# Turned score rows and reordered loads in a graph attention block, and a propagation in three parts of the sum, on one core

## The chip, the cores and the metric

The kernel runs on one core of one Trainium2 chip. The metric is the time on the device in microseconds (us) for one launch. Times of whole runs and the time of the profiled execution are given apart; the span is the time from the first to the last instruction in the profile.

## The reference

Two graph layers and two dense layers over x, 3125 nodes by 1024, with about 53,000 edges, each added to x:

```python
edge_index = jnp.stack([src, dst])
x = x + _L0_gnn_ref(_layernorm(x), edge_index, W, att_src, att_dst, bias)
x = x + _L0_ffn_ref(_layernorm(x)[None], W_r, W_k, W_v, mu_r, mu_k)[0]
x = x + _L1_gnn_ref(_layernorm(x), edge_index, W, b)
x = x + _L1_ffn_ref(_layernorm(x)[None], W, b, logits, u)[0]
```

What the change touches are the first and the third:

```python
# _L0_gnn_ref: graph attention, 4 heads of 256 columns
xp = (x @ W).reshape(N, H, C)
a_src = jnp.einsum('nhc,hc->nh', xp, att_src)
a_dst = jnp.einsum('nhc,hc->nh', xp, att_dst)
e = leaky_relu(a_src[src] + a_dst[dst], 0.2)
alpha = softmax of e over the edges of each dst
out = relu(segment_sum(xp[src] * alpha, dst) + bias)

# _L1_gnn_ref: graph convolution
h = x @ W.T + b
deg_inv_sqrt = deg ** (-0.5)
out = segment_sum(deg_inv_sqrt[row] * deg_inv_sqrt[col] * h[col], row)
```

## The kernel before

The 3125 nodes are NB = 25 tiles of P = 125 rows. D = 1024 columns are two halves of HALF = 512 or four heads of C = 256. Every matmul with weights is made of three, since both operands are split into a rounded part and the rest ("hi" and "lo"). Each engine has its own instruction list, written out by hand; semaphores count what is done. SP issues all loads and stores, in one order, on one queue. Helper `rows_dma` (L56, L57) writes each as two transfers. The stages of `program` follow one another, each closed by `sem.end_stage()`:

- `gat` from 0 to about 1900 us. A dense matrix of edge counts (u16, 3125 by 3125, in DRAM as `counts`) is built beside the projection of x. It begins as the identity (`store_eye`, in parts of EYE_PARTS tiles, SP's list). The ends of the edges are loaded in tiles (`load_ends`, L837), compared on DVE with the help of TensorE (`spread`, L1419), and GpSimd adds the edges to the counts with indirect DMAs (L1397). The projection of a tile is 48 matmuls (`project_tile`, L1438). ACT evicts it (L986, L990), DVE sums the scores of the tile into `sc` (L1085), SP stores xp (`store_xp`) and writes the source scores as rows into DRAM (`store_scores`, L845 to L849), where a row per head is then read back, broadcast over all partitions (`load_row`).
- The attention proper starts when all of this is there. It goes over 50 visits (`VISITS`) of a pair of heads and a block of 125 target nodes, each visit of two units, one per head. A unit takes scores and counts to weights on DVE and ACT (L1255, L1287, L1012, L1302, L1018, L1309), transposes them on TensorE (L1462) and multiplies them with xp of the head (L1474). Visits that share a pair of heads form runs; RUN_FIRST = [0, 7, 19, 28, 35, 40, 44, 48] are their first visits. At the start of a run SP loads xp for the two new heads, 2.8 MB each (`load_xp`). In iteration v, SP's list has in this order: `load_xp` of the second head if a run begins at v; `load_counts(v + 2)`; score rows of the next run if it begins at v + 2; `store_x1(v - 1)`; `load_rest(v + 1)` (x of the next visit); `load_xp` of the first head of the run that begins at v + 1. `cnt` has three buffers and `load_counts(v)` waits until visit v - 3 has been weighed.
- `mix_chain` (to 3184 us) has four passes over all tiles, the last of which, G, makes h, the input of the propagation, and stores it. Weights are in two alternating sets, `w_hi` and `w_lo`.
- `propagate` (to 3846 us) computes x3 = x2 + dinv * (counts @ h). For each half of the columns, g = 0 and 1, all 25 tiles of h are loaded in five pieces, rounded by ACT (L2072) into `hh` and the rest by DVE (L2118) into `hl`. Then block by block of 125 target nodes the counts against all 25 tiles (683.6 + 79.3 KB in pieces of 250 B) are loaded, rounded (L2082), their rest made (L2093), and 25 + 25 matmuls go into one PSUM bank (L2132). 25 more with the rest of the counts are jumped over (`pe.If`) unless a count is large. DVE adds x2 and SP stores a block of 512 columns. Most blocks run in a loop of the engines (`Fori`); the last three of each half are written out (`passes`).
- `Expert` (to 4192 us), untouched.

Of the kernel before, what the change touches and what calls it, by code (L numbers as in the profile page):

```python
# [20 lines left out]
F32 = mybir.dt.float32  # L21
F32R = mybir.dt.float32r
# [455 lines left out]
NC = 8  # L478
# [3 lines left out]
class Block2:  # L482


    def __init__(self, g, i, k):
        self.g, self.i, self.k = g, i + k // 2 if k >= 2 else i, k % 2

    def next(self):
        return Block2(self.g, self.i, self.k + 1)

    def blocks(self):
        return self.g * NB + (self.i * 2 + (self.k + 1))

    def slots(self, j):
        return self.g * (2 * NB) + (self.i * 4 + (2 * self.k + j + 1))

    def chunks(self, j, c):
        return self.g * (2 * NB * NC) + (self.i * (4 * NC) + ((2 * self.k + j) * NC + c + 1))

    def use(self):  # L500

        return self.g * ((NB + 1) // 2 if self.k == 0 else NB // 2) + (self.i + 1)

    def index(self, scale, plus=0):

        return self.i * (2 * scale) + (self.k * scale + plus)


def passes(eng, number, start, body):

    for g in range(number):
        start(g)
        with eng.Fori(0, (NB - SEEN) // 2) as i:
            for k in range(2):
                body(Block2(g, i, k), SEEN)
        for left in reversed(range(SEEN)):
            b = NB - 1 - left
            body(Block2(g, b // 2, b % 2), left)


# [21 lines left out]
EYE_PARTS = [5, 4, 4, 4, 4, 4]  # L542
# [39 lines left out]
def gat(nc, sem, ident, x, w, att_src, att_dst, bias, src, dst, ends, lows, xp, score_rows, counts, x1, dinv, many):  # L582
    with ExitStack() as keep, ExitStack() as memory:
# [12 lines left out]
        together = sb("together", [1, 1], I32)  # L596

# [152 lines left out]
        sc_out = [own("sc_out0"), own("sc_out1")]  # L750
# [50 lines left out]

        def chunk_no(u, c):
            return u * NC + c + 1

        with nc.Block() as block:
            @block.sync
            def _(sp):
# [43 lines left out]
                load_x(0)  # L851
                edges(src_i, src)
                edges(dst_i, dst)
                for c in range(KC):
                    load_w(c)
                    if c in (1, 3):
                        load_x((c + 1) // 2)
                sp.wait_ge(ends_made, 4)
                store_ends(0, dst_r)
                store_ends(1, src_r)  # L860
                sp.wait_ge(low_made, 2)
                with nc.allow_non_contiguous_dma(reason="a column becomes a row"):
                    sp.dma_start(lows.rearrange("e (c r) -> r e c", c=4), low[:, :, :]).then_inc(low_stored, 16)
                sp.wait_ge(eye_set, 2)
                store_eye(0)
                sp.wait_ge(low_stored, 16)
                sp.dma_start(low_b[:, :, :], lows[:, 0:EG].partition_broadcast(NB)).then_inc(low_in, 16)
                store_eye(1)
                sp.wait_ge(w_lo_made, KC)
                sp.wait_ge(ends_stored, 64)  # L870
                load_ends(0)
                load_ends(1)
                sp.wait_ge(keys_made, 4)
                for i, att in enumerate((att_src, att_dst)):
                    rows_dma(sp, att_sb[:, i, :], att.rearrange("h c -> (h c)").partition_broadcast(P), att_in)
# [1425 lines left out]
```

## Time and profile before

| | us |
|---|---|
| three runs | 4226.61, 4221.48, 4209.48 |
| median of the runs | 4221.48 |
| profiled execution | 4193.82 |
| its span | 4192.1 |
| TensorE busy | 3880.7 |
| DVE busy | 2558.8 |
| ACT busy | 1385.6 |
| GpSimd busy | 1232.2 |

Engines are named PE (TensorE matmul), PEld (its weight load, which overlaps PE), DVE, ACT, POOL (GpSimd) and SP; SPq is SP issuing DMAs. PEclk is the granted clock of TensorE as a share of full speed. In rows of instructions, "a <- b" is the output and the input by the program's names, and a bracket at the end gives the idle time of the engine ahead of the row and what ended it. In rows of waits, "A <- B: total, times, longest" says that A waited for B. A matmul's duration in a row overlaps that of the next; the distance of two starts says what one costs.

### The profile page before, as it was taken

The page shows a single profiled execution, that of the slowest core. Times are in us where ns is not written, and L with a number is a line of the kernel's source. Part 1 is how long each engine was busy: PE and PEld are TensorE (multiplying, and loading weights), DVE is VectorE, ACT ScalarE, POOL GpSimd, SP SyncE. Part 2 cuts the span into 40 slices and gives each one's busy share as a digit, 9 for nine tenths or more (in the row PEclk, how much of TensorE's full clock was granted, in tenths as well). Part 3 has the DMA queues.
Part 4 walks back from the last instruction along what each step waited for, and adds up shares of the span by engine and source line. Part 5 has one row for each costly group of instructions (what it writes and reads, how often), then busy time and mean ns, then how long its engine had stood idle before and what let it go on. Part 6 is the DMA issues. An engine that isn't in the chain of part 4 may idle for free. (4 is left out here: it accounts for less than half of the span.)

```text
span 4192.1 us, 50977 instructions
## 1 busy us (share of the span) xinstructions
PE 3880.7 (93%) x18567; PEld 3195.5 (76%) x18567; DVE 2558.8 (61%) x3687; ACT 1385.6 (33%) x1419; POOL 1232.2 (29%) x539
## 2 busy tenths in 40 slices
PE   5999599999999999994999999999996997997999
PEld 3666488888888888884888888888884775785787
DVE  6999698898998978884664442333443333332554
ACT  1111365666666666662222211110002222222100
POOL 0466697997898971000000000000000000000000
PEclk7999799999999999997999999999997998998999
DMA  8666636227236465553665544664225667664222
GB/s 250 102 72 61 116 66 124 45 47 142 50 70 111 80 119 126 125 126 112 196 190 152 157 138 130 192 184 133 88 81 119 111 112 135 112 112 111 84 88 69
DMA packets 526977, 486.40 MB, mean 116 GB/s; under 512 B 373634, under 2 KB 423936, under 8 KB 524766
## 3 DMA queue, kind: packets, MB, share of 16 engines
q1 hardware_dynamic: 349966, 482.53, 47.3%
q0 software_dynamic: 176800, 1.07, 4.8%
q8 instruction: 131, 2.15, 0.2%
q14 instruction: 80, 0.66, 0.1%
HBM read 334.41 MB, written 135.33 MB: 112 GB/s over the span
## 5 line engine op out<-in xcount | busy, mean ns | idle before, releaser
L1397 POOL DMA_INDIRECT counts<-gat_add,gat_cell x425 | 1176.2, 2768 | 416.5 <-issue 260.1
L1474 PE MATMUL gat_acc<-gat_xp,gat_flipped 125*125 125x257 f32 x5000 | 1232.5, 384 | 3.7 <-DMA gat_xp<-xp 3.1
L1474 PEld LDWEIGHTS gat_acc<-gat_xp,gat_flipped 125*125 125x125 f32 x5000 | 887.1, 190 | 108.6 <-issue 2.5
L1959 PE MATMUL chain_acc<-chain_w_hi,chain_x_hi 128*125 128x512 f32 x1600 | 643.0, 402 | 16.1 <-DVE chain_w_lo L1835 16.1
L1959 PE MATMUL chain_acc<-chain_w_lo,chain_x_hi 128*125 128x512 f32 x1600 | 633.6, 396 | 0.0
L1959 PE MATMUL chain_acc<-chain_w_hi,chain_x_lo 128*125 128x512 f32 x1600 | 632.2, 395 | 0.0
L1024 ACT ACTIVATE gat_flipped<-gat_turned 125x375 f32<-125x375 f32 (+1 forms) x800 | 372.2, 493 | 516.9 <-PE gat_turned L1462 516.7
L1462 PEld LDWEIGHTS gat_turned<-ident,gat_wt 125*125 125x125 f32 x2500 | 401.7, 191 | 141.6 <-DVE gat_wt L1309 50.2
L1840 DVE TENSOR_TENSOR chain_x_lo<-chain_flat,chain_x_hi 128x1000 fp32r<-128x1000 f32 x100 | 120.0, 1200 | 624.0 <-ACT chain_x_hi L1745 624.0
L1462 PE MATMUL gat_turned<-ident,gat_wt 125*125 125x125 f32 x2500 | 407.9, 275 | 89.8 <-DVE gat_wt L1309 89.8
L1302 DVE SCALAR_TENSOR_TENSOR gat_wt<-gat_wt 125x3125 f32<-125x3125 f32 x100 | 341.5, 3415 | 77.7 <-ACT gat_wt L1012 75.8
L1915 POOL TENSOR_TENSOR chain_rstd<-chain_var,chain_minus_half 125x1 f32<-125x1 f32 x50 | 29.2, 584 | 1204.5 <-DVE chain_var L1788 1204.5
L2132 PE MATMUL prop_acc<-prop_hh,prop_c_hi 125*125 125x512 f32 x1250 | 311.0, 405 | 65.7 <-ACT prop_hh L2072 63.5
L1959 PEld LDWEIGHTS chain_acc<-chain_w_hi,chain_x_hi 128*125 128x125 f32 x1600 | 298.4, 187 | 87.9 <-DVE chain_w_lo L1835 18.7
L1959 PEld LDWEIGHTS chain_acc<-chain_w_hi,chain_x_lo 128*125 128x125 f32 x1600 | 299.7, 187 | 74.8
L1309 DVE TENSOR_TENSOR gat_wt<-gat_wt,gat_cnt 125x1625 f32<-125x1625 f32 x200 | 350.5, 1795 | 6.4 <-ACT gat_wt L1018 6.4
L1959 PEld LDWEIGHTS chain_acc<-chain_w_lo,chain_x_hi 128*125 128x125 f32 x1600 | 299.0, 187 | 69.3
L1287 DVE CUSTOM_DVE_ANT_0 gat_wt<-gat_srow,gat_gone 125x3125 f32<-125x3125 f32 x100 | 341.2, 3412 | 7.6 <-DMA gat_srow<-score_rows 1.3
L2132 PEld LDWEIGHTS prop_acc<-prop_hh,prop_c_hi 125*125 125x125 f32 x1250 | 237.6, 191 | 131.2 <-ACT prop_hh L2072 38.7
L444 POOL TENSOR_TENSOR exp_x_rstd<-exp_x_var,exp_x_minus_half 125x1 f32<-125x1 f32 x25 | 13.4, 537 | 997.7 <-DVE exp_x_var L426 997.7
L2132 PE MATMUL prop_acc<-prop_hl,prop_c_hi 125*125 125x512 f32 x1250 | 300.6, 397 | 0.0
L1012 ACT ACTIVATE gat_wt<-gat_wt,gat_sc 125x3125 f32<-125x3125 f32 x100 | 289.2, 2892 | 29.8 <-DVE gat_top L1287 29.8
(172 smaller groups left out, 4390.0 us busy)
## 6 DMA issues: line engine op xcount, KB each, us to landing
gat_cnt<-counts SPq DMA_DIRECT2D x50, 683.6 KB
prop_cnt<-counts SPq DMA_DIRECT2D x50, 683.6 KB
chain_xc<-x SPq DMA_DIRECT2D x50, 448.0 KB
gat_xp<-xp SPq DMA_DIRECT2D x15, 1456.0 KB
gat_xp<-xp SPq DMA_DIRECT2D x15, 1344.0 KB
gat_srow<-score_rows SPq DMA_DIRECT2D x14, 1367.2 KB
counts<-gat_eye SPq DMA_DIRECT2D x5, 2735.2 KB
gat_x<-in_x SPq DMA_DIRECT2D x25, 448.0 KB
```

The source lines that it names most:

```text
L1012: nc.scalar.activation(wt[:, u % 4, :], wt[:, u % 4, :], ACT.Identity, bias=sc[:, b, HEADS + 2 * g + j:HEADS + 2 * g + j + 1]).then_inc(sc ...
L1024: nc.scalar.activation(flipped[:, c % BUFS, 0:CHUNKS[c], :], turned[0:P, c % BUFS, 0:CHUNKS[c], 0:P], ACT.Copy).then_inc(chunk_flipped, 1)
L1287: nc.vector.tensor_tensor_reduce(out=wt[:, s, :], in0=srow[:, j, :], in1=gone[:, :], scale=1.0, scalar=-3.4e38, op0=ALU.add, op1=ALU.max, ...
L1302: nc.vector.scalar_tensor_tensor(out=rows, in0=rows, scalar=SLOPE, in1=rows, op0=ALU.mult, op1=ALU.max).then_inc(leaky_made, 1)
L1309: nc.vector.tensor_tensor(rows, rows, cnt[:, (u // 2) % 3, b0 * P:b1 * P], ALU.mult).then_inc(weighted, 1)
L1397: nc.gpsimd.indirect_dma_start(counts, bass.IndirectOffsetOnAxis(cell[:, q:q + 1], 0), add[:, q:q + 1], None, compute_op=ALU.add).then_inc ...
L1462: last = nc.tensor.transpose(turned[0:P, c % BUFS, b - START[c], 0:P], wt[:, u % 4, b * P:(b + 1) * P], ident[0:P, 0:P])
L1474: last = nc.tensor.matmul(acc[0:P, j, 0:C + 1], flipped[:, c % BUFS, b - START[c], :], xps[j][:, b, :], start=(b == 0), stop=(b == NB - 1))
L1840: nc.vector.tensor_tensor(x_lo[:, s % 2, :, :], flat[:, :, 0:P], x_hi[:, s % 2, :, :].bitcast(F32), ALU.subtract).then_inc(x_lo_made, 1)
L1915: nc.gpsimd.tensor_tensor(rstd[:, b, :], var[:, b, :], minus_half[:, :], ALU.pow).then_inc(rstd_made, 1)
L1959: last = nc.tensor.matmul(acc[0:P, b, span], left[:, b, c, :], right[:, p % 2, c, span], start=(c == 0 and m == 0), stop=(c == KC - 1 and ...
L2132: done = nc.tensor.matmul(acc[0:P, blk.k, :], c[:, blk.k, b, :], h[:, b, :], start=first and b == 0, stop=last and b == NB - 1)
```

## The change

It has these parts.

- **Score rows.** TensorE transposes the four source scores of a tile (`turn_scores`), after matmul 30 of the tile two later, into a spare place of the PSUM tile `flat`; ACT copies them to `rows_sb` (`copy_scores`); SP stores four rows of 500 B. Before, a column was written out as a row, in pieces of 4 B. `turn_flat(t)` waits also for the copy of tile t - 3. TensorE waits for all copies before the attention begins.
- **Identity and ends.** EYE_PARTS goes from 5, 4, ... to 3, 5, 5, ..., and the second part is stored after the first two loads of ends.
- **End of the projection.** The first counts and the early score rows (22 tiles) are loaded inside the last iteration, before the last stores of scores and xp. DVE's wait for the stores of xp moves from before its first step of the attention to its first `finish`.
- **Run boundaries.** Counts for the visit two after the first of a run aren't loaded after the second head's xp, but one iteration earlier, between `load_rest` and the load of the first head's xp.
- **Shared buffer.** One set of chain weights lies in `region`, which outlives the chain. In pass G, ACT and DVE write the rounded part and the rest of the first eight tiles of h straight into it (`round_h`, `rest_h`).
- **Propagation.** `spread_nodes` takes the place of `propagate`. The sum over the 25 tiles of h is cut into three parts of 8, 9 and 8 tiles, and the columns aren't cut. A tour is one block of 125 target nodes in one part: 2 x 2 x 8 (or 9) matmuls, 75 tours in all. The first part adds x2 and writes x3; the next two read x3 and write it again. Counts are read once, x three times. Tiles 8 to 24 of h are loaded one every second tour, into the other buffer of two. All is written out, without loops; the matmuls of the rest of the counts are still jumped over in each tour.

```diff
-EYE_PARTS = [5, 4, 4, 4, 4, 4]
+EYE_PARTS = [3, 5, 5, 4, 4, 4]
...
                 def store_scores(t):
-                    sp.wait_ge(scored, t + 1)
-                    with nc.allow_non_contiguous_dma(reason="a column becomes a row"):
-                        sp.dma_start(score_rows[:, t * P:(t + 1) * P].rearrange("h p -> p h"), sc[:, t, 0:HEADS]
-                                     ).then_inc(sc_out[0 if t < EARLY_ROWS else 1], 16)
+                    sp.wait_ge(scores_copied, t + 1)
+                    sp.dma_start(score_rows[:, t * P:(t + 1) * P], rows_sb[:, t % 3, :]).then_inc(sc_out[t % 3], 16)
...
-                store_eye(1)
                 sp.wait_ge(w_lo_made, KC)
                 sp.wait_ge(ends_stored, 64)
                 load_ends(0)
                 load_ends(1)
+                store_eye(1)
...
                         store_xp(t - 1)
-                        store_scores(t - 1)
+                    if t >= 3:
+                        store_scores(t - 3)
+                    if t == NB - 1:
+                        load_counts(0)
+                        scores_stored(sp, EARLY_ROWS)
+                        for j in range(2):
+                            load_row(0, j, 0, EARLY_ROWS * P)
                     if t + 2 < TILES_E:
                         load_ends(t + 2)
...
+                store_scores(NB - 3)
+                store_xp(NB - 1)
+                store_scores(NB - 2)
                 store_scores(NB - 1)
-                store_xp(NB - 1)
-                sp.wait_ge(sc_out[1], 16 * (NB - EARLY_ROWS))
+                scores_stored(sp, NB)
...
-                    if v + 2 < NV:
+                    if v + 2 < NV and v not in RUN_FIRST[1:]:
                         load_counts(v + 2)
...
                     if v + 1 in RUN_FIRST[1:]:
+                        if v + 3 < NV:
+                            load_counts(v + 3)
                         load_xp(RUN_OF[v + 1], 0)
...
+                def copy_scores(t):
+                    act.wait_ge(scores_turned, t + 1)
+                    reach(act, sc_out[t % 3], 16 * (t // 3))
+                    place = score_place(t)
+                    nc.scalar.activation(rows_sb[:, t % 3, :], flat[0:HEADS, place, 0:P], ACT.Copy).then_inc(scores_copied, 1)
...
                         deviation(t + 3)
+                    if t >= 2:
+                        copy_scores(t - 2)
                     evict(t)
...
                     reach(pe, x_lo_made, t)
+                    reach(pe, scores_copied, t - 3)
...
+                def turn_scores(t):
+                    pe.wait_ge(scored, t + 1)
+                    pe.wait_ge(x_lo_made, min(t + 4, NB))
+                    reach(pe, scores_copied, t)
+                    nc.tensor.transpose(flat[0:HEADS, score_place(t), 0:P], sc[:, t, 0:HEADS], ident[0:P, 0:P]
+                                        ).then_inc(scores_turned, 1)
...
                                 number += 1
+                                if number == 30 and t >= 2:
+                                    turn_scores(t - 2)
...
+                def round_h(s):
+                    act.wait_ge(finished, s - V_PASS * NB + 1)
+                    nc.scalar.activation(even_hi[0:P, s - G_PASS * NB, :], out_sb[:, s % 2, :], ACT.Copy).then_inc(h_hi_made, 1)
...
+                        if 2 <= t < FIRST + 2:
+                            dve.wait_ge(h_hi_made, t - 1)
...
+SPANS = [(0, 8), (8, 17), (17, 25)]
...
+                def load_counts(n):
+                    reach(sp, c_lo_made, n - 2)
+                    rows_dma(sp, cnt[:, n % 3, 0:width(n), :], counts3[:, first:last, b * P:(b + 1) * P], cnt_in[n % 3])
...
+                def load_x(n):
+                    reach(sp, finished, n - 2)
+                    if part > 0:
+                        stored(sp, n - NB)
+                    rows_dma(sp, xin[:, n % 3, :], (x2 if part == 0 else x3)[b * P:(b + 1) * P], x_in[n % 3])
...
+                for n in range(TOURS):
+                    load_counts(n + 3)
+                    for q in tiles_of(n + 2):
+                        load_tile(q)
+                    load_x(n + 2)
+                    if n >= 1:
+                        store(n - 1)
...
+                def product(n, c, tiles, first=False, last=False):
+                    for half in range(D // HALF):
+                        span = slice(half * HALF, (half + 1) * HALF)
+                        for i in range(width(n)):
+                            done = nc.tensor.matmul(acc[0:P, n % 2, span], c[:, n % 2, i, :], tiles[:, i, span],
+                                                    start=first and i == 0, stop=last and i == width(n) - 1)
+                    return done
...
+                for n in range(TOURS):
+                    part, b = place(n)
+                    pe.wait_ge(c_lo_made, n + 1)
+                    reach(pe, finished, n - 1)
+                    if b == 0 and part > 0:
+                        pe.wait_ge(h_lo_made, SPANS[part][1] - FIRST)
+                    product(n, c_hi, hs_hi[part], first=True)
                     with pe.If(large > 0):
+                        product(n, c_lo, hs_hi[part])
+                    product(n, c_hi, hs_lo[part], last=True).then_inc(multiplied, 1)
```

## Rows read from the trace of the kernel before

**Rows 1.** The page, busy time: us, share of the span, instructions.

```profile
PE 3880.7 (93%) x18567; PEld 3195.5 (76%) x18567; DVE 2558.8 (61%) x3687; ACT 1385.6 (33%) x1419; POOL 1232.2 (29%) x539
```

**Rows 2.** TensorE's waits over the whole span: total us, times, longest.

```profile
PE gat_turned L1462 <- DVE gat_wt L1309: 89.8, 8, 42.5
PE prop_acc L2132 <- ACT prop_hh L2072: 63.5, 10, 21.7
...
PE gat_rows_ps L1419 <- DMA gat_ends_sb<-ends: 27.6, 2, 24.7
...
PE gat_acc L1474 <- DMA gat_xp<-xp: 3.1, 3, 1.9
```

**Rows 3.** Timeline of SP's queue, 36 to 62 us: start, length, what.

```profile
38.41 0.57 SPq L56 DMA_DIRECT2D counts<-gat_eye  x1
...
40.45 5.14 SPq L837 DMA_DIRECT2D gat_ends_sb<-ends  x4
```

**Rows 4.** Windows: busy us by engine (instructions), PEclk, DMA share, GB/s.

```profile
40.00:60.00 20.00, 0.00 (x0) 0.00 (x0) 1.31 (x8) 0.00 (x0) 0.00 (x0) 0.50 0.91 284
200.00:300.00 100.00, 98.10 (x400) 67.17 (x399) 98.47 (x446) 14.68 (x28) 58.18 (x30) 1.00 0.61 72
3000.00:3100.00 100.00, 100.00 (x467) 81.13 (x466) 37.49 (x57) 8.05 (x8) 6.55 (x18) 1.00 0.29 91
```

**Rows 5.** Timeline of all engines, 440 to 486 us (start, length).

```profile
465.21 0.08 DVE L1333 MEMSET gat_xp<- 125x25 f32 x1 [20.57 <-DMA xp<-gat_xp_o]
...
467.63 3.42 DVE L1287 CUSTOM_DVE_ANT_0 gat_wt<-gat_srow,gat_gone 125x3125 f32<-125x3125 f32 x1 [1.31 <-DMA gat_srow<-score_rows]
...
483.12 3.06 PE L1462 MATMUL gat_turned<-ident,gat_wt 125*125 125x125 f32 x13 [42.48 <-DVE gat_wt L1309]
```

**Rows 6.** Timeline of SP's queue, 425 to 470 us.

```profile
436.47 0.32 SPq L56 DMA_DIRECT2D gat_srow<-score_rows  x1
...
464.27 0.31 SPq L56 DMA_DIRECT2D gat_srow<-score_rows  x1
```

**Rows 7.** DVE's waits, 500 to 2060 us.

```profile
DVE gat_gone L1255 <- DMA gat_cnt<-counts: 77.3, 6, 14.7
```

**Rows 8.** Timeline of SP's queue, 630 to 760 us.

```profile
635.67 0.35 SPq L56 DMA_DIRECT2D gat_xin<-in_x  x1
...
662.85 0.36 SPq L56 DMA_DIRECT2D gat_xin<-in_x  x1
...
692.64 1.39 SPq L56 DMA_DIRECT2D gat_cnt<-counts  x1
...
754.53 0.35 SPq L56 DMA_DIRECT2D gat_xin<-in_x  x1
```

**Rows 9.** TensorE's waits, 700 to 900 us.

```profile
PE gat_turned L1462 <- DVE gat_wt L1309: 8.1, 1, 8.1
```

**Rows 10.** Timeline of TensorE, 3184 to 3245 us.

```profile
3206.26 2.47 PE L2132 MATMUL prop_acc<-prop_hh,prop_c_hi 125*125 125x512 f32 x5 [21.70 <-ACT prop_hh L2072]
```

**Rows 11.** Timeline of all engines, 3184 to 3260 us.

```profile
3198.73 2.81 ACT L2082 ACTIVATE prop_c_hi<-prop_cnt 125x3125 fp32r<-125x3125 uint16 x1 [35.41 <-DMA prop_cnt<-counts]
3201.64 3.42 DVE L2093 TENSOR_TENSOR prop_c_lo<-prop_cnt,prop_c_hi 125x3125 fp32r<-125x3125 uint16 x1 [15.77 <-ACT prop_c_hi L2082]
```

**Rows 12.** Timeline of TensorE, 3250 to 3280 us.

```profile
3254.03 5.95 PE L2132 MATMUL prop_acc<-prop_hh,prop_c_hi 125*125 125x512 f32 x25
...
3277.25 2.94 PE L2132 MATMUL prop_acc<-prop_hh,prop_c_hi 125*125 125x512 f32 x12
```

**Rows 13.** Timeline of TensorE, 3827 to 3856 us.

```profile
3834.35 5.94 PE L2132 MATMUL prop_acc<-prop_hh,prop_c_hi 125*125 125x512 f32 x25
3840.13 5.99 PE L2132 MATMUL prop_acc<-prop_hl,prop_c_hi 125*125 125x512 f32 x25
```

**Rows 14.** DMA queues, 3300 to 3480 us: packets, MB, share of 16 engines.

```profile
q1 hardware_dynamic: 52517, 19.99, 62.6%
```

**Rows 15.** DMA queues, 2700 to 2800 us.

```profile
q1 hardware_dynamic: 5659, 18.98, 65.8%
```

More of the change, by code:

```diff
@@ L479 @@
 SEEN = 3
[L482 to L518, printed above, removed]
 WG = 2
@@ L749, in gat @@
         scored = own("scored")
-        sc_out = [own("sc_out0"), own("sc_out1")]
+        scores_turned = own("scores_turned")
+        scores_copied = own("scores_copied")
+        sc_out = [own(f"sc_out{b}") for b in range(3)]
         rows_in = [own("rows_in0"), own("rows_in1")]
@@ L1998, in propagate @@
+        cnt = sb("cnt", [P, 3, WIDEST, P], U16)
+        c_hi = sb("c_hi", [P, 2, WIDEST, P], F32R)
+        c_lo = sb("c_lo", [P, 2, WIDEST, P], F32R)
+        xin = sb("xin", [P, 3, D], F32)
+        out_sb = sb("out", [P, 2, D], F32)
+        acc = ctx.enter_context(nc.psum_tensor("spread_acc", [128, 2, D], F32))
+        h_in = [own(f"h_in{b}") for b in range(3)]
         h_hi_made = own("h_hi_made")
         h_lo_made = own("h_lo_made")
-        held = own("held")
-        cnt_in = [own("cnt_in0"), own("cnt_in1")]
@@ new lines, in place, with width, tile_round, tiles_of @@
+        def place(n):
+            return divmod(n, NB)
+        def width(n):
+            first, last = SPANS[n // NB]
+            return last - first
+        def tile_round(q):
+            return 1 + 2 * q if FIRST + q < SPANS[1][1] else NB + 2 + 2 * (FIRST + q - SPANS[2][0])
+        def tiles_of(n):
+            return [q for q in range(NB - FIRST) if tile_round(q) == n]
+        def tile_place(q):
+            part = 1 if FIRST + q < SPANS[1][1] else 2
+            return part, FIRST + q - SPANS[part][0]
@@ L2059, in _ @@
-                begin(0)
-                passes(sp, 2, start, body)
-                for b in range(2):
-                    sp.wait_ge(x3_out[b], ROWS_SEM * (1 + 2 * ((NB + 1 - b) // 2)))
+                def load_counts(n):
+                    if n >= TOURS:
+                        return
+                    part, b = place(n)
+                    first, last = SPANS[part]
+                    reach(sp, c_lo_made, n - 2)
+                    rows_dma(sp, cnt[:, n % 3, 0:width(n), :], counts3[:, first:last, b * P:(b + 1) * P], cnt_in[n % 3])
@@ new lines, in finish @@
+                def finish(n):
+                    part, b = place(n)
+                    dve.wait_ge(multiplied, n + 1)
+                    dve.wait_ge(x_in[n % 3], ROWS_SEM * (n // 3 + 1))
+                    if n >= 2:
+                        stored(dve, n - 2)
+                    nc.vector.scalar_tensor_tensor(out=out_sb[:, n % 2, :], in0=acc[0:P, n % 2, :], scalar=dinv[:, b:b + 1],
+                                                   in1=xin[:, n % 3, :], op0=ALU.mult, op1=ALU.add).then_inc(finished, 1)
@@ L2140, in body @@
+                for n in range(TOURS):
+                    part, b = place(n)
+                    pe.wait_ge(c_lo_made, n + 1)
[3 more added lines that the diff above has]
+                    product(n, c_hi, hs_hi[part], first=True)
                     with pe.If(large > 0):
-                        part(blk, c_lo, hh, h_hi_made)
-                    part(blk, c_hi, hl, h_lo_made, last=True).then_inc(multiplied, 1)
```

322 lines of the change are left out of this document (154 added, 168 removed).

## The prediction

> **What bounds the kernel now.** I read the page's table of busy time first: TensorE is busy 93% of the 4192.1 us span, every other engine 61% or less [rows 1]. So the time is TensorE's work plus its pauses, and the change leaves the number of large matmuls as it was. The waits of TensorE, in the second view, are therefore the list of what can be won: 89.8 us for the weighed scores of the attention, 63.5 us for the rounded tiles of h in the propagation, 27.6 us for the edge ends in the projection, 3.1 us for loads of xp [rows 2]. I then went to the timeline at each and asked which transfer or step came last, and to the windows for how full DVE and the DMA engines are there.
>
> **1. Loads of the edge ends (order of the identity copies).** SP issues the second identity copy at 38.41 and the ends only at 40.45 [rows 3]; in 40 to 60 us TensorE does nothing, the DMA engines are 91% busy and move 284 GB/s [rows 4]. It is a full queue served in order: TensorE waited 24.7 us for those ends [rows 2]. Before the change nine tiles of the identity (two parts, 5 + 4) stand ahead of the ends, each 125 x 3125 x 2 B = 0.78 MB; after it three do. Six tiles less are 4.69 MB, at 284 GB/s 16.5 us. Not all of it comes through: the edge comparison also needs a broadcast load and SP's own issue time, some 4 us. I take 12 us, from 5 (x's fourth tile, which is behind the same copies, is late instead) to 16. If nothing else were ready, that fourth tile is next late. Moving the rest of the copy behind the ends costs nothing on TensorE, since the identity is needed only by the scatter.
>
> **2. Turned scores.** Each of 25 tiles gets one more transpose on TensorE, a copy of 4 x 125 on ACT and a store of four 500 B rows in place of 500 writes of 4 B. No row shows such a transpose; the nearest are 13 of 125 x 125 in 3.06 us, 0.235 each [rows 5], so from nearly nothing to 0.3 us each, 25 of them 0 to 8 us of TensorE; in 200 to 300 us DVE is as full as TensorE (98.47 beside 98.10), ACT 14.68% [rows 4], so most of it falls beside DVE's work. For ACT the nearest row is the copy of 125 x 3125 in 2.81 us [rows 11]; a 25th of its length can't cost more than a good part of 1 us, and 25 of them fit 85% idle time. New waits: TensorE's `turn_scores` waits for scores two tiles old, and `turn_flat(t)` for the copy of tile t-3; behind both stand all matmuls of the next tile, and DVE behind these. Both have a tile of slack (some 15 us). I take -1 us, from 0 to -8.
>
> **3. From projection to attention.** The last projection matmul ends at about 440.6 and TensorE resumes at 483.12 after 42.48 us [rows 5]. The chain: early rows issued 436.47, the rest 464.27 once all score stores have landed [rows 6]; DVE starts at 465.21 when the store of xp is reported landed, compares scores from 467.63 [rows 5], and from there to TensorE the order of DVE and ACT steps (483.12 - 467.63 = 15.5 us from landed rows) is unchanged. The change issues the early rows some 2 to 3 us earlier (their wait is for 22 tiles, no longer behind the stores of tile 23), the last stores are small, and DVE no longer waits for xp at all. Still, 2.7 MB of rows and 0.7 MB of counts are ahead of them; at 284 GB/s 12 us and more where the small writes are among them. The last rows could go at about 456 to 459 instead of 464.27: gain 5 to 8; zero if the full queue sets it. I take 6, from 0 to 9.
>
> **4. Run boundaries.** DVE waits 77.3 us in six places for counts [rows 7]. At the first, SP issues x for visit 7 at 662.85 and the counts of visit 9 only at 692.64, after two loads of xp [rows 8], though its buffer is free at that time. From 635.67 to 662.85 a visit takes 27.18 us; from 662.85 to 754.53 three visits take 91.68 [rows 8], 10.1 us more than 3 x 27.18. TensorE's own wait there is 8.1 [rows 9], so some 2 us are lost at the low clock after it. Of its 89.8 us [rows 2], 42.5 are the start of the attention and 2.3 a small wait behind it; the six boundaries have 45.0, and with 2 us each behind them 57. With the counts issued right behind x at 663.7, 29 us earlier, they land long before they are needed. What is queued behind this load on SP: the first load of xp, issued at 668.38 in the trace, so 4 us of room, and a load of 0.78 MB at the idle share there passes in that time. Next late are the loads of xp (3.1 us already seen [rows 2]) and, in the first runs, the scatter. I take 52 of 57, from 30 to 57.
>
> **5. Rounding h in the chain.** ACT gets 8 copies of 125 x 1024 and DVE 8 subtractions, each about 1.1 to 1.3 us, in the last pass. There DVE is 37.49% busy and TensorE 100% [rows 4]; the new wait in DVE's `finish` is for a copy a tile (11 us) old. Behind it stand only DVE's steps for the next tiles, with 60% of the time free. Cost 0; were the cover gone it is 8 x 2.4 = 19 us.
>
> **6. Propagation in three parts.** The stage runs from the chain's last matmul at 3184.56 (3206.26 less 21.70 [rows 10]) to the last product at 3840.13 + 5.99 = 3846.1 [rows 13], 661.5 us. A block is 50 matmuls in 11.61 us (3254.03 to 3277.25 are two [rows 12]); 50 blocks are 580.5, so 81 us are start-up and the change of columns in the middle: ten waits for rounded tiles of h, the first of 21.70, 63.5 us together [rows 2, 10], and matmuls at the low clock behind them. After the change the number stays 2500, again 0.232 us each, so 580.5. The first tiles are in place, so the start needs only: end of stage (about 5 us; counts were rounded at 3198.73 after a load of 0.78 MB [rows 11]), a load of 0.25 MB, ACT and DVE for 1000 elements, a third of 2.81 and 3.42 [rows 11], some 0.95 and 1.15. I put the first matmul at 3196, 11.3 us after the chain instead of 21.7. No later place waits for a whole set: tiles 8 to 24 come one every second tour, and for the third part into the buffer of the first. A cold start costs about 3 us more of low clock. The last finish and store are 1024 wide, 1 us. Sum: 3196 + 580.5 + 3 + 1 = 3780.5 against 3846.1, 65 us, from 40 to 68.
>
> Whether DMA carries it: in 3300 to 3480 the engines are 62.6% busy (52517 packets, 19.99 MB) [rows 14] and in 2700 to 2800, with 4 KB rows almost alone, 65.8% for 18.98 MB [rows 15]. The second is 16 x 100 x 0.658 / 18.98 = 55.5 engine-us per MB. Taking this for the 2 KB rows of the first (8.2 MB, 455 of its 1803 engine-us), its 48500 pieces of 250 B cost 27.8 ns each. A tour of 8 tiles: 1000 pieces 27.8, x in and out (1.02 MB) 57, together 85 of 16 x 7.43 = 119 engine-us, 0.71; with a tile of h 28 more, 0.95. The 17 tiles spread on every second tour keep the mean of such stretches at 0.83. DMA was at 0.91 in 40 to 60 [rows 4], so it fits, with three buffers to level it, but not by much.
>
> **Sum.** 12 - 1 + 6 + 52 + 0 + 65 = 134 us. The profiled execution is 4193.8 (4192.1 span, 1.7 around it); 4193.8 - 134 = 4060. It lies 27.7 under the median of the runs, 4221.5, which gives 4088. The case's own range: 4060 to 4125.
>
> **Rivals.**
> A. The DMA engines bound the propagation. If no stretch gets above the 0.658 of [rows 15], then 50 x 85 + 25 x 88.3 + 17 x 28.4 = 6940 engine-us take 6940 / (16 x 0.658) = 659 us instead of 580.5, 79 less gain: 4167. For it: tours with a tile want 0.95; against: 0.91 was reached.
> B. Jumps (the side of slower). Each of the 75 tours jumps over a block of 16 or 18 matmuls of the low part in a stream that is now unrolled. If the code behind the jump isn't there, TensorE waits for a load of code; the nearest row for a small load is the last score rows, issued 464.27, landed by 467.63, 3.4 us [rows 5, 6]. 75 x 3.4 = 255: 4221 + 255 - 134 = 4342. It decides from 134 / 75 = 1.8 us a tour. Against it: the blocks at the end of each half are unrolled with the same jump, and the one from 3834.35 to 3840.13 took 5.78 for 25 matmuls [rows 13], no pause. The Trainium skill (Runtime: NRT & Kernel Launch, Instruction fetch mechanics) says that a taken branch to a target outside the current two pages forces a fetch before execution goes on; these jumps are short, so by that rule most stay inside the pages, and only where it holds for each tour would the time be that of B.
> C. The transfers are late anyway: the ends and the last rows wait in the full queue (0 of 18 us) and at the boundaries the first load of xp takes the place of the counts (27 of 52). Gain 65 - 1 + 27 = 91: 4130. For it: the queue at 0.91 and 3.1 us of waits for xp already; against: 29 us of room for the counts.
> D. The change does what it says only in the propagation (elsewhere the counts are held by the scatter, not by their place in the queue): gain 65, 4156. Against it: beyond the first runs the scatter is ahead.
>
> **How the numbers follow.** Forecast 0.68, C 0.12, A 0.08, D 0.05, B 0.03, and 0.04 for something slower that I did not think of or a smaller loss of each kind. Time 4088. The range reaches from the large ends (16, 0, 9, 57, 68: 150 us, 4071, less the spread of the runs, 4209 to 4227) at 4052 to C and most of D, 4150. About 0.5% (21 us) is what a measurement of this kernel can tell from no change: faster by more 0.94, within 0.02, slower by more 0.04.
>
> **What would show it.** Step 1: the wait for ends is about 12, not 24.7. Step 2: tiles keep 15.5 us in 200 to 300. Step 3: TensorE's pause about 36 us. Step 4: no DVE wait for counts in the attention, xin to xin 27.2 across boundaries. Step 6: first product about 11 us after the chain, tours at 7.43 and 8.36 us without a wait; DMA share 0.7 to 0.85. It would be wrong with tours over 8 us and a DMA share stuck near 0.66 (A), with idle time without a releaser behind each jump (B), or with waits for xp grown at the boundaries (C).

## The result and the profile after

| | before, us | changed, us | ratio, 95% interval |
|---|---|---|---|
| first, 4 runs each | 4224.05 (4209.48 to 4226.93) | 4048.42 (4045.19 to 4050.59) | 0.959 [0.9566, 0.9614] |
| second, 15 runs and 5 | 4190.42 (4182.2 to 4195.75) | 4044.24 (4038.82 to 4049.51) | 0.9652 [0.9639, 0.9665] |
| third, 9 and 4 | 4193.14 (4184.77 to 4197.6) | 4047.14 (4044.07 to 4051.98) | 0.9656 [0.9638, 0.9673] |
| fourth, 9 and 2 | 4189.06 (4181.46 to 4192.88) | 4046.36 (4045.18 to 4047.53) | 0.9657 [0.9629, 0.9685] |

The kernel became 3.4 to 4.1% faster. The forecast was 4088 with a range from 4052, so the time lies just below the range. The changed kernel has the same time in all four comparisons; the kernel before has 4224 in the first and about 4190 in the others. The last three ran on three different chips; which chip the first ran on isn't on record.

The page's table of busy time of the changed kernel (span 4048.8 us), to be read against [rows 1]: TensorE's share is up from 93 to 95%, its busy time is 22.8 us shorter.

```profile
PE 3857.9 (95%) x18592; PEld 3176.5 (78%) x18592; DVE 2531.1 (63%) x3702; ACT 1330.4 (33%) x1484; POOL 1223.1 (30%) x539
```

TensorE's waits over the whole span of the changed kernel, against [rows 2]. What is to be seen: 89.8 us for weighed scores became 29.0, of which 26.7 are the one pause at the start; the ten waits for rounded h are gone and one of 11.7 us for the rest of the counts stands for them; 27.6 for ends became 13.1; the loads of xp didn't grow. DVE's 77.3 us of waits for counts [rows 7] are gone altogether.

```profile
PE gat_turned L1457 <- DVE gat_wt L1294: 29.0, 2, 26.7
...
PE gat_rows_ps L1412 <- DMA gat_ends_sb<-ends: 13.1, 2, 10.8
PE spread_acc L2162 <- DVE spread_c_lo L2126: 11.7, 1, 11.7
...
PE gat_acc L1469 <- DMA gat_xp<-xp: 1.6, 1, 1.6
```

Timeline of TensorE, 425 to 475 us, against [rows 5], and of SP's queue in the same stretch, against [rows 6]. TensorE's last work of the projection ends at 432.2 (436.18 less 3.95), 8.4 us earlier than the 440.6 of before; the late score rows go at 444.59 instead of 464.27; TensorE resumes with the attention 31.0 us after the projection instead of 42.5.

```profile
436.18 0.37 PE L1405 MATMUL gat_flat<-ident,gat_sc 125*4 125x125 f32 x1 [3.95 <-DVE gat_sc L1070]
463.27 3.06 PE L1457 MATMUL gat_turned<-ident,gat_wt 125*125 125x125 f32 x13 [26.73 <-DVE gat_wt L1294]
```

```profile
426.82 0.31 SPq L56 DMA_DIRECT2D gat_srow<-score_rows  x1
...
444.59 0.31 SPq L56 DMA_DIRECT2D gat_srow<-score_rows  x1
```

Timeline of SP's queue, 580 to 760 us, against [rows 8]: the counts (643.87) now come right behind x of visit 7 and ahead of xp; from 642.97 to 722.80 three visits take 79.8 us instead of 91.7.

```profile
615.80 0.35 SPq L56 DMA_DIRECT2D gat_xin<-in_x  x1
...
642.97 0.36 SPq L56 DMA_DIRECT2D gat_xin<-in_x  x1
...
643.87 0.32 SPq L56 DMA_DIRECT2D gat_cnt<-counts  x1
...
648.51 0.32 SPq L56 DMA_DIRECT2D gat_xp<-xp  x1
...
722.80 0.35 SPq L56 DMA_DIRECT2D gat_xin<-in_x  x1
```

Timeline of TensorE at both ends of the propagation, against [rows 10, 13]. The chain's last matmul ended at 3105.8, the first product starts 11.7 us later, and the last ends at 3701.1 (3718.81 less 17.73): 595.3 us for the stage against 661.5, and between the two no wait at all.

```profile
3117.53 22.66 PE L2162 MATMUL spread_acc<-region,spread_c_hi 125*125 125x512 f32 x90 [11.73 <-DVE spread_c_lo L2126]
```

```profile
3689.74 11.34 PE L2162 MATMUL spread_acc<-region,spread_c_hi 125*125 125x512 f32 x48
3718.81 1.51 PE L358 MATMUL exp_turned<-ident,exp_xn 125*128 125x125 f32 x6 [17.73 <-DVE exp_xn L433]
```

Windows of the changed kernel (columns as in [rows 4]): from 200 to 300 us the DMA share fell from 0.61 to 0.41 while GpSimd's scatter rose from 58 to 85 us; the propagation ran at shares of 0.71, 0.66 and 0.58.

```profile
40.00:60.00 20.00, 13.41 (x26) 7.49 (x27) 8.70 (x38) 0.00 (x0) 0.00 (x0) 0.50 0.99 334
200.00:300.00 100.00, 97.84 (x398) 66.74 (x398) 98.39 (x439) 14.06 (x30) 85.19 (x43) 1.00 0.41 66
3120.00:3300.00 180.00, 180.00 (x772) 142.99 (x771) 66.82 (x57) 33.63 (x33) 0.00 (x0) 1.00 0.71 196
3300.00:3500.00 200.00, 200.00 (x863) 159.84 (x863) 70.18 (x57) 35.09 (x32) 0.00 (x0) 1.00 0.66 178
3500.00:3700.00 200.00, 200.00 (x860) 159.01 (x859) 62.78 (x53) 26.04 (x25) 0.00 (x0) 1.00 0.58 163
```

By stage, from the two traces: projection 8.4 us less, start of the attention 11.4, attention 61.1 (from its first transpose to its last product 1378.0 instead of 1439.1), propagation 66.2, chain and expert 3.8 more: 143.3 of span. The forecast had 11 for the projection (steps 1 and 2), 6, 52, 65 and 0.

### The profile page after: what moved, and what is told of

The parts are those of the page before. It is cut to its first block and busy times, and to the rows that moved or that the text cites. A ratio compares the mean times of both kernels' runs of the same rounds, so it can differ in the third digit from the quotient of the medians.

```text
span 4048.8 us, 50176 instructions
## 1 busy us (share of the span) xinstructions
PE 3857.9 (95%) x18592; PEld 3176.5 (78%) x18592; DVE 2531.1 (63%) x3702; ACT 1330.4 (33%) x1484; POOL 1223.1 (30%) x539
## 5 line engine op out<-in xcount | busy, mean ns | idle before, releaser
L1979 PE MATMUL chain_acc<-region,chain_x_hi 128*125 128x512 f32 x1600 | 509.2, 400 | 18.2 <-DVE region L1843 18.2
L2162 PE MATMUL spread_acc<-region,spread_c_hi 125*125 125x512 f32 x1600 | 375.0, 396 | 11.7 <-DVE spread_c_lo L2126 11.7
L2162 PEld LDWEIGHTS spread_acc<-region,spread_c_hi 125*125 125x125 f32 x1600 | 297.5, 186 | 89.0 <-DVE spread_c_lo L2126 12.2
L1979 PEld LDWEIGHTS chain_acc<-region,chain_x_hi 128*125 128x125 f32 x1600 | 294.4, 187 | 90.5 <-DVE region L1843 20.6
L2126 DVE TENSOR_TENSOR spread_c_lo<-spread_cnt,spread_c_hi 125x1000 fp32r<-125x1000 uint16 (+1 forms) x75 | 93.3, 1244 | 382.9 <-ACT spread_c_hi L2105 382.9
L1979 PE MATMUL chain_acc<-chain_w_hi,chain_x_hi 128*125 128x512 f32 x800 | 319.5, 399 | 0.0
L1979 PE MATMUL chain_acc<-region,chain_x_lo 128*125 128x512 f32 x800 | 316.4, 395 | 0.0
L1979 PE MATMUL chain_acc<-chain_w_lo,chain_x_hi 128*125 128x512 f32 x800 | 315.3, 394 | 0.0
L1979 PE MATMUL chain_acc<-chain_w_hi,chain_x_lo 128*125 128x512 f32 x800 | 314.8, 393 | 0.0
```

Source lines behind the costliest of these rows:

```text
L1979: last = nc.tensor.matmul(acc[0:P, b, span], left[:, b, c, :], right[p % 2][:, c, span], start=(c == 0 and m == 0), stop=(c == KC - 1 and ...
L2162: done = nc.tensor.matmul(acc[0:P, n % 2, span], c[:, n % 2, i, :], tiles[:, i, span], start=first and i == 0, stop=last and i == width(n) ...
```

## The experiments

**The kernel before again**, unchanged, on one later chip and then on another.

> The kernel before, unchanged, for a second profiled execution. Open question: the profiled execution of before took 4193.8 us while its four runs took 4209 to 4227, and the changed kernel's profiled execution (4050.6) lies among its own runs (4045 to 4051). Theory F (the frame): a typical execution of before is some 30 us longer than the one that was profiled, in pauses that the change removes, so this trace shows 4210 to 4225 us with the extra time at one place: at the run boundaries (TensorE's wait for weighed scores over 89.8 us) or in the loops and group starts of the old propagation (over 661.5 us for the stage). Rival: the difference lies evenly over all stages (each stage about 0.7% longer), or outside the span; then it says nothing on the change. If the trace again has about 4194 us, the place stays open here and the comparisons of the other kernels must show it.

Measured: 4185.71 us (ratio 0.9991 [0.9981, 1.0] to the runs beside it), span 4183.0. The trace repeats that of before within 2.4 us in each wait; its projection ends 5.6 us earlier, at 435.0. So the profiled execution, 4193.8, is an ordinary one of a kernel that takes 4181 to 4199; the first comparison's 4224 isn't in it.

> The kernel before once more, for a trace on the chip of this call. If this is a chip on which before takes 4209 to 4227, the trace shows where the 30 us are: theory W, in pauses that the change removes (the sum of TensorE's waits for weighed scores, 90.4 us elsewhere, for rounded h, 61.9, for ends, 26.1, is larger by some 30); rival G, the granted clock is lower or every stage is longer by the same share. If before takes 4184 to 4198 here too, the gap stays unexplained and the document says so.

Measured: 4187.06 (1.0002 [0.999, 1.0013]). TensorE's waits are again those of before:

```profile
PE gat_turned L1462 <- DVE gat_wt L1309: 89.5, 8, 41.0
PE prop_acc L2132 <- ACT prop_hh L2072: 62.5, 10, 21.6
...
PE gat_rows_ps L1419 <- DMA gat_ends_sb<-ends: 27.4, 2, 25.6
```

> The changed kernel beside it: 4045 to 4050 by theory W wherever it runs; by rival G about 4075 where before takes 4220.

Measured: 4046.36 in two runs. No trace of before at 4220 came, so where its 30 us more are isn't shown. What is shown is that the changed kernel doesn't have them where it was compared with such runs.

**The changed kernel again**, beside runs of before at 4190.

> The changed kernel as it is, on the chip on which the kernel before took 4188 us. Theory chip: before's 4209 to 4227 and 4184 to 4198 are two chips (or two placements of its memory), and the changed kernel was timed where before is slow. If before is slower there in pauses that the change removes, the changed kernel has the same 4045 to 4050 here, gain 140 (the sum of the parts, 64 + 80 = 144, and my own 134). Rival: the difference of the chips acts on every kernel, and it has 4010 to 4020 here, gain 170.

Measured: 4044.24 against 4190.42, 146.2 us. The kernel before took about 4190 on this chip (not the one with 4188) too, and the changed kernel stayed where it was, as the first theory has it; the rival's 4010 to 4020 didn't come.

**The propagation alone**: the chain's rounding of h, `region` and `spread_nodes` in the kernel before.

```diff
-        propagate(nc, sem, h, counts, dinv, many, x2, x3)
+        spread_nodes(nc, sem, region, h, counts, dinv, many, x2, x3)
```

> The kernel before with the new propagation and the rounding of h in the chain, and the old attention block. By my step 6 it gains 65 us in its trace (the two traces at hand give 596.0 us from the chain's last matmul to the last product, against 661.5). If the 32 us by which the runs gain more than the traces (175.6 against 143) come from the old propagation, its median gains 95 to 100 us against before; if they come from the attention block, 63 to 68. DMA-bound theory (rival A): the stage is over 620 us when measured alone.

Measured: 4123.79 against 4188.11, 64.3 us, ratio 0.9849 [0.9832, 0.9865]. In its trace the stage takes 596.4 us, so rival A doesn't hold. Its waits over the span: the propagation has the one at its start, the attention's are as before.

```profile
PE gat_turned L1462 <- DVE gat_wt L1309: 89.1, 8, 41.6
...
PE spread_acc L2164 <- DVE spread_c_lo L2128: 11.4, 1, 11.4
```

**The attention block alone**: the score rows, the order of the identity, the end of the projection and the boundaries, with the old propagation.

> The kernel before with everything changed in the attention block and its projection, and the old chain and propagation. By the traces at hand this part gains 8.4 us in the projection, 11.4 at the start of the attention and 61.1 in it, together 81. If the further 32 us come from the attention block, its median gains about 110 against before; if from the propagation, 78 to 83.

Measured: 4108.3, 79.8 us, 0.9808 [0.9791, 0.9824]. The two halves add up: 64.3 + 79.8 = 144.1, and both together gave 146.2 (4190.42 to 4044.24, on another chip).

**The boundaries alone.**

```diff
-                    if v + 2 < NV:
+                    if v + 2 < NV and v not in RUN_FIRST[1:]:
                         load_counts(v + 2)
...
                     if v + 1 in RUN_FIRST[1:]:
+                        if v + 3 < NV:
+                            load_counts(v + 3)
                         load_xp(RUN_OF[v + 1], 0)
```

> The kernel before with one edit: the counts at each run boundary are loaded one place earlier, ahead of the first head's xp. My step 4 put this at 52 us (30 to 57). The trace should show no DVE wait for counts from 500 to 1900 us and visits of 27.2 us across the boundaries; the attention from its first transpose to its last product falls from 1439 us to 1378. If the further 32 us of before's runs are waits at the boundaries, the median gains 80 to 90; if not, 52 to 62. Rival C (the loads of xp take the counts' place): 25 to 30.

Measured: 4132.84, 55.3 us, 0.9863 [0.9844, 0.9881]. Its waits over the span: of TensorE's 43.7 us for weighed scores 41.4 are the start, so the six boundary waits are gone, and with them DVE's waits for counts. The attention takes 1383.4 us instead of 1439.1; what is late next are xp's loads, 6.0 us in four waits.

```profile
PE prop_acc L2134 <- ACT prop_hh L2074: 63.2, 10, 21.5
PE gat_turned L1464 <- DVE gat_wt L1311: 43.7, 2, 41.4
...
PE gat_acc L1476 <- DMA gat_xp<-xp: 6.0, 4, 1.9
```

**The ends alone.**

```diff
-EYE_PARTS = [5, 4, 4, 4, 4, 4]
+EYE_PARTS = [3, 5, 5, 4, 4, 4]
...
-                store_eye(1)
                 sp.wait_ge(w_lo_made, KC)
                 sp.wait_ge(ends_stored, 64)
                 load_ends(0)
                 load_ends(1)
+                store_eye(1)
```

> The kernel before with only the order of the identity parts and the edge ends changed. Step 1 put it at 12 us. The trace should show a wait for ends of 10 to 11 us instead of 23.8 to 24.7; if the projection is bound by DVE later on (DVE 98% busy from 200 to 300 us), what is won early stays won only when DVE resumes earlier too: gain 8 to 13. Rival: the next loads are late instead (x's fourth tile), gain 0 to 5.

Measured: 4187.98 against 4190.42, ratio 0.9996 [0.9987, 1.0006]: nothing that can be told from no change. The first wait shrank to 8.3 us, but the timeline of TensorE, 60 to 150 us, has three waits for ends that come later, the longest at 128.73; all four make 23.2 us, where the kernel before has 26.1 in its second trace and 27.6 in [rows 2]. DVE, which had no such wait, now waits 7.74 us for x's fourth tile (at 61.06), as the rival has it.

```profile
86.67 0.46 PE L1419 MATMUL gat_rows_ps<-gat_ends_sb,gat_pair 2*125 2x500 f32 x1 [4.55 <-DMA gat_ends_sb<-ends]
...
128.73 0.75 PE L1419 MATMUL gat_rows_ps<-gat_ends_sb,gat_pair 2*125 2x500 f32 x1 [8.70 <-DMA gat_ends_sb<-ends]
```

SP's queue just before (100 to 150 us): the ends issued at 123.63 stand behind two columns of scores, each 500 writes of 4 B. That it is these writes which hold them up is argued here, and borne out by the next two runs.

```profile
118.77 0.64 SPq L848 DMA_DIRECT2D score_rows<-gat_sc  x1
...
123.15 0.43 SPq L848 DMA_DIRECT2D score_rows<-gat_sc  x1
123.63 6.89 SPq L837 DMA_DIRECT2D gat_ends_sb<-ends  x2
```

**The score rows and the end of the projection alone**, with the old order of identity and ends and the old boundaries (the `store_scores`, `copy_scores` and `turn_scores` parts of the change).

> The kernel before with the turned score rows and the new end of the projection, but the old order of the identity parts and the old run boundaries. My steps 2 and 3 put this at 6 - 1 = 5 us. New theory (interaction): the 500 writes of 4 B per tile hold up what is queued behind them, the loads of edge ends above all (with the ends alone moved up, a wait of 8.7 us for ends appeared at 128.7 and the gain was 2.4 us). Then this kernel gains the 11 us of the shorter start of the attention and the 3 us of the old second wait for ends, 12 to 16, and the DMA share at 200 to 400 us falls from about 0.62 to 0.41.

Measured: 4177.83 against 4193.14, 15.3 us, 0.9963 [0.9951, 0.9976]. Its waits up to 480 us: the wait for weighed scores at the start is 27.7 and was 41.9 (second trace of before). TensorE now also waits 4.0 us for the last tiles' scores ahead of it, so the whole pause went from 42 to 32.1, about 10 us. The only wait for ends is the first; the second, at 128.6 in the kernel before, is gone. The projection isn't shorter for it: it ends at 438.0, where five traces with the old projection have 435.0 to 440.6. Where the other 5 of the 15.3 us are isn't shown. Its windows show the DMA share at 0.44 (before: 0.61 [rows 4]) and the scatter at 86.90 us.

```profile
PE gat_turned L1494 <- DVE gat_wt L1331: 27.7, 1, 27.7
PE gat_rows_ps L1449 <- DMA gat_ends_sb<-ends: 25.6, 1, 25.6
```

```profile
120.00:150.00 30.00, 29.41 (x121) 20.23 (x121) 29.58 (x136) 4.68 (x10) 20.20 (x11) 1.00 0.38 75
200.00:300.00 100.00, 98.10 (x403) 67.09 (x401) 98.43 (x452) 16.40 (x35) 86.90 (x44) 1.00 0.44 75
```

DMA queues from 200 to 300 us in the kernel before, then here (SP's queue: packets, MB, share):

```profile
q1 hardware_dynamic: 6244, 7.02, 46.4%
```

```profile
q1 hardware_dynamic: 3327, 7.31, 25.2%
```

The single packets of that stretch say where the share went. In the kernel before, the 4 B packets took 10 ns each, 40 of 972 engine-us in all. But the 4 KB packets, x's rows behind them in the queue, took 653 ns on the mean, and the two packets of each load of ends 1017 ns; here they took 229 and 279. So the small writes cost little themselves and make what is queued behind them slow.

**Score rows and ends together**, still with the old boundaries.

> The kernel before with both: turned score rows, end of the projection and the order of identity and ends, with the old run boundaries. If the two interact, this gains clearly more than their sum (2.4 + the gain of the scores alone): 20 to 25 us, since all parts of the attention block gave 79.8 and the boundaries alone 55.3. If they only add up, 15 to 18.

Measured: 4171.26, 21.9 us, 0.9944 [0.9925, 0.9963]. The parts sum to 17.7. The interval, 16 to 31 us, holds both theories, so the time alone doesn't show the interaction. The traces do. With the tiny writes gone, moving the ends leaves 12.2 us of waits for ends, and not the 23.2 of the ends alone. The projection ends at 430.8 us here, at 438.0 with the score rows alone and at 441.5 with the ends alone. The run with the whole attention block changed has 430.1, the four traces of the changed kernel 428.1 to 432.2; the old projection has 435.0 to 440.6. Neither change shortens the projection by itself, and both together do, by some 8 us. The last matmul of the projection with the ends alone, then here (timelines of TensorE):

```profile
441.07 0.40 PE L1438 MATMUL gat_acc_p<-gat_w_hi,gat_x_lo 128*125 128x512 f32 x1
```

```profile
430.31 0.40 PE L1468 MATMUL gat_acc_p<-gat_w_hi,gat_x_lo 128*125 128x512 f32 x1
```

Its waits up to 480 us:

```profile
PE gat_turned L1494 <- DVE gat_wt L1331: 29.6, 2, 27.4
...
PE gat_rows_ps L1449 <- DMA gat_ends_sb<-ends: 12.2, 3, 9.3
```

**A smaller first part of the identity.**

```diff
-EYE_PARTS = [3, 5, 5, 4, 4, 4]
+EYE_PARTS = [1, 5, 5, 5, 5, 4]
```

> The changed kernel with identity parts of 1, 5, 5, 5, 5, 4 tiles, so one tile of 0.78 MB ahead of the ends instead of three. TensorE's wait for the ends went from 24.75 us with nine tiles ahead to 10.79 with three, 2.33 us a tile, 336 GB/s. Queue theory: with one tile ahead the wait is about 6 us, and the kernel gains 3 to 4 us, unless x's fourth tile (DVE waited 7.0 us for it) or the last edge tiles take it. Rival: the ends are bound by their own chain now (low keys stored, read back, SP's issue at 40.3), then the wait stays at 10 to 11 and the time is the same.

Measured: 4052.46, 0.9665 [0.9652, 0.9679] where the changed kernel has 0.9652 [0.9639, 0.9665]: no gain, if anything a loss of 8 us. TensorE's timeline, 40 to 140 us: the first wait follows the queue, 24.75, 10.79 and now 5.75 us with nine, three and one tile ahead. But it comes back as 5.99 and 7.66, and DVE (second fence) waits 10.72 for x. The projection ends at 436.9, later than in any trace of the changed kernel (428.1 to 432.2), which is where the loss is.

```profile
42.10 0.78 PE L1412 MATMUL gat_rows_ps<-gat_ends_sb,gat_pair 2*125 2x500 f32 x1 [5.75 <-DMA gat_ends_sb<-ends]
...
65.07 0.75 PE L1412 MATMUL gat_rows_ps<-gat_ends_sb,gat_pair 2*125 2x500 f32 x1 [5.99 <-DVE gat_equal L1084]
...
90.00 0.74 PE L1412 MATMUL gat_rows_ps<-gat_ends_sb,gat_pair 2*125 2x500 f32 x1 [7.66 <-DMA gat_ends_sb<-ends]
```

```profile
61.60 1.28 DVE L1028 BATCH_NORM_STATS2 gat_stats<-gat_x 125x6 f32<-125x512 f32 x2 [10.72 <-DMA gat_x<-in_x]
```

**x's fourth tile first.**

```diff
-                store_eye(1)
...
                 load_x(3)
+                store_eye(1)
```

> The changed kernel with x's fourth tile loaded ahead of the second identity part instead of behind it. In the changed kernel DVE waits 7.0 us for that tile at 62.4, and TensorE loses 2.3 us each at 65.9 (DVE) and 87.8 (ends). If the order of the queue decides, DVE's wait is gone and the kernel gains 2 to 4 us against the changed one. Rival: the bytes are the same before the next ends, so the wait moves there, 0.

> The changed kernel again, to stand beside the variant with x first in the same call: 4044 to 4049. If before takes some 4220 on this call's chip and the changed kernel stays at 4045 to 4050, the gap of 32 us between the two measured gains is in what before does on that chip; if before takes about 4188, the ratio is 0.965.

Measured: 4048.65 beside 4047.14 for the changed kernel, no difference. (The second identity part now also stands behind the load of the attention weights.) The wait for the fourth tile is gone, and the next one takes its place: DVE waits 11.04 us at 82.76, TensorE 10.25 for ends at 88.81 (timelines of TensorE and of DVE). The order of the queue moves this stall, as the rival has it.

```profile
46.22 0.78 PE L1412 MATMUL gat_rows_ps<-gat_ends_sb,gat_pair 2*125 2x500 f32 x1 [9.57 <-DMA gat_ends_sb<-ends]
...
88.81 0.75 PE L1412 MATMUL gat_rows_ps<-gat_ends_sb,gat_pair 2*125 2x500 f32 x1 [10.25 <-DMA gat_ends_sb<-ends]
```

```profile
82.76 1.29 DVE L1028 BATCH_NORM_STATS2 gat_stats<-gat_x 125x6 f32<-125x512 f32 x2 [11.04 <-DMA gat_x<-in_x]
```

**Two more stores per tour.**

```diff
+                    for i in range(2):
+                        rows_dma(sp, spare[b * P:(b + 1) * P, i * D:(i + 1) * D], out_sb[:, n % 2, :], spare_out[n % 2])
                     rows_dma(sp, x3[b * P:(b + 1) * P], out_sb[:, n % 2, :], x3_out[n % 2])
```

> The changed kernel with two more stores of the finished block per tour into a spare tensor, 1.02 MB more per tour; this adds work and leaves out none. It measures how far the new propagation was from the bound of the DMA engines. In the changed kernel they were busy 0.71, 0.66 and 0.58 of three stretches, so about 80 engine-us per tour of 7.74 us (16 x 7.74 = 124). Two stores are 57 more at 55.5 engine-us per MB: 137, so 8.6 us a tour if the share can be 1.0 and 9.0 at 0.95: the stage 65 to 95 us longer. If the engines could not be filled beyond some 0.7 (rival A), 12.2 us a tour and 330 us longer.

Measured: 4046.75 us in one execution, none of the 65 to 95 us. Only the pause behind the last product grew, from 17.7 to 21.2 us. DMA queues from 3120 to 3300 us in the changed kernel, then here, and TensorE's waits over the propagation here: 56.87 MB instead of 35.08 at a share of 99.1%, and still one wait, the start.

```profile
q1 hardware_dynamic: 34959, 35.08, 71.0%
```

```profile
q1 hardware_dynamic: 39377, 56.87, 99.1%
```

```profile
PE spread_acc L2169 <- DVE spread_c_lo L2132: 11.8, 1, 11.8
```

## Why the prediction missed, step by step

- **The frame** is the step that failed most. "It lies 27.7 under the median of the runs, 4221.5, which gives 4088" carried a distance between two sets of executions over to a kernel that wasn't measured. The range was hung on the same median. The changed kernel's profiled execution (4050.59) is one of its own runs, and before has 4181 to 4199 in 64 later runs on four chips, around its profiled 4193.8. In that frame the forecast was 4193.8 - 134 = 4060, and 4044 to 4048 are the medians measured. What makes before take 4220 in one set stays open.
- **The sum**, 134 us, was 12 too small (146.2 measured beside runs of before at 4190). In the two traces it was 9 too small (143.3), and the terms most mis-sized there are step 4 (61.1 where 52 was put) and step 3 (11.4 where 6 was put).
- **Step 1**, 12 us for the ends: sized by the first wait only. By itself it gave 2.4 us, not told from nothing; beside the score rows the projection became 7.2 us shorter by it (438.0 to 430.8). The mechanism (a full queue served in order) was right, and for that very reason the stall moves: 24.75, 10.79 and 5.75 us with nine, three and one tile ahead, and later waits in return.
- **Step 2**, -1 us, left out its main effect. I priced what the turned rows cost TensorE and not what 500 writes of 4 B do to the loads behind them. The DMA share from 200 to 300 us fell by a third, packets of the ends' loads took 279 ns instead of 1017, and the ends' second wait went. By itself this doesn't shorten the projection (438.0); it is what makes step 1 come through. Steps 1 and 2 were summed as if independent, and they aren't. What the transposes cost TensorE no run shows apart.
- **Step 3**, 6 us (0 to 9): 11.4 in the trace. The last rows left at 444.59, 12.4 us after the projection's end, where they had left 23.6 after it, and I had put them 15 to 18 after it. That is all of the gain: from these rows to TensorE's first transpose it takes 18.7 us now and took 18.9, so that DVE no longer waits for xp shows no gain of its own. How much of the earlier start is due to the early rows, the order of the stores or the missing tiny writes wasn't separated.
- **Step 4**, 52 us: 55.3 alone. In the whole change the attention gained 61.1; 4.4 of the difference are waits for xp, 6.0 us alone and 1.6 in the whole (0.3 to 1.6 in its four traces). Why these are fewer there wasn't tried. The 57 that I had counted as all there was to win was nearer than the 52 that I took.
- **Step 5**, 0: the chain took 1234.8 us against 1234.0.
- **Step 6**, 65 us: 64.3 alone. The start was put at 11.3 us after the chain and is 11.7. No jump showed (rival B): 2500 matmuls took from 3117.53 to 3701.1, 583.6 us, against my 580.5 + 3. The Trainium skill (Runtime: NRT & Kernel Launch, Instruction fetch mechanics) says that a taken branch to a target outside the current two pages forces a fetch. No such fetch shows in these 583.6 us; whether each target lay inside the pages no row shows. The DMA share, put at 0.7 to 0.85, was 0.71, 0.66 and 0.58, lower than my price per piece made it.
- **Rival A** fell twice: no tour waited at a share of 0.71, nor at 0.99. Its price was wrong too. By 55.5 engine-us per MB and 27.8 ns per piece the 3120 to 3300 stretch of the changed kernel would fill 1.56 + 0.78 = 2.34 of the 2.88 thousand engine-us it has, 0.81; it had 0.71. The one with more stores (26,923 pieces, some 50 MB in long rows) would need 3.5 of 2.88; it had 0.99 and nothing was late. The single packets show both prices too high: a piece of 250 B took 29.5 ns in the old propagation, from which the price came, and 20.7 in the new one; 4 KB took 213 ns in the changed kernel and 188 with two more stores, 52 and 46 engine-us per MB. So packets didn't get slower as the engines filled. What makes the same packet cheaper in one stretch than in another wasn't tried.
- **Rivals C and D** fell with step 4: 55.3 us, where C has 27 and D none. The first half of C, that the ends wait in the full queue all the same, holds for the ends alone (2.4 us) and not for the whole.

## What to carry to other kernels

Sum a forecast against the profiled execution, and give the median only as that sum scaled by the ratio, with the spread between sets of runs in the range. Price a removed transfer by its number of pieces and by what is queued behind it, not only by the engines that prepare it: with the ends moved, 500 writes of 4 B per tile cost the projection some 10 us more than the transposes and copies that replace them (441.5 against 430.8). Where a queue is full, moving one load forward moves the stall; look for the next two loads before counting the gain, and move it only where the queue has slack behind, as at the run boundaries (29 us of room, 55 us gained).

## What was not expected of the hardware

- The DMA engines moved 317 GB/s at a share of 99% from 3120 to 3300 us with no wait of TensorE, while the same kernel with 196 GB/s showed 71%. A share of 0.66 in a trace was no ceiling and 0.71 no near miss. The price of a packet was no constant: 250 B took 29.5 ns in one stretch and 20.7 in another.
- Small writes weigh on the DMA share far beyond their bytes, and do so through the packets behind them: from 200 to 300 us it fell from 0.61 to 0.41 at nearly the same rate (72 and 66 GB/s). In the six traces with columns written as rows the 4 KB packets took 649 to 724 ns on the mean, in eight without 224 to 237. GpSimd's scatter got through 43 indirect DMAs in that stretch instead of 30.
- The kernel before had two levels, 4209 to 4227 in the first comparison and 4181 to 4199 in the later ones on four chips; the changed kernel had one, 4039 to 4052. The cause wasn't found.
